# Multiplying two gate and up tiles, not one, in token halves across the end of cross-attention

**Profile.** How to read it: one execution, slowest core, us unless ns; L and a number is a source line. 1 busy time by engine, 2 the same in 40 slices (tenths; PEclk the granted TensorE clock), 3 DMA queues, 4 the chain that set the end, 5 groups by cost and what they waited for, 6 DMA issues and landing times.

```text
span 764.9 us, 11284 instructions
## 1 busy us (share of the span) xinstructions
PE 740.2 (97%) x3764; PEld 619.2 (81%) x3764; DVE 508.7 (67%) x669; ACT 387.0 (51%) x969; POOL 309.0 (40%) x334
## 2 busy tenths in 40 slices
PE   7999999999999999999999999999999969999994
PEld 6888888888888888888888888888888747888873
DVE  6457736864675577457836864675447877998897
ACT  3365536443553555265536443553566655656642
POOL 4352314322331432152314322331334543689886
PEclk9999999999999999999999999999999999999998
DMA  9412033212313040213023101303500002212102
GB/s 298 117 57 79 1 106 110 78 41 65 131 57 96 10 168 9 96 57 111 0 86 110 58 33 34 132 5 123 165 1 2 1 0 56 69 55 77 28 10 110
DMA packets 43807, 54.34 MB, mean 71 GB/s; under 512 B 7400, under 2 KB 26024, under 8 KB 43784
## 3 DMA queue, kind: packets, MB, share of 16 engines
q1 hardware_dynamic: 43784, 54.05, 21.9%
HBM read 43.16 MB, written 10.88 MB: 71 GB/s over the span
## 4 chain that ended last, share of the span: by engine, by line
PE 89%; DVE 4%; issue 2%; POOL 2%; ACT 1%; DMA 1%; POOLq 0%; SPq 0%; DVEq 0%; ACTq 0%
PE psum L439 20%; PE psum L441 20%; PE psum L440 20%; PE psum L566 7%; PE psum L628 5%; PE psum L629 5%; PE psum L575 3%; PE psum L650 2%; PE psum L651 2%; PE psum L445 1%; DVE stats L1096 1%; PE psum L459 1%; DMA xacc<-in_x 1%; DVE xacc L1212 1%; PE psum L544 0%
## 5 line engine op out<-in xcount | busy, mean ns | idle before, releaser
L1012 POOL TENSOR_TENSOR probs<-probs,rowinv 128x512 f32<-128x512 f32 x64 | 71.2, 1112 | 308.5 <-DVE rowinv L1241 308.5
L830 ACT ACTIVATE probs<-probs,negmax 128x128 f32<-128x128 f32 x256 | 99.8, 391 | 60.3 <-DVE negmax L1228 60.3
L439 PE MATMUL psum<-xt_hi,wq_hi 128*128 128x512 f32 x256 | 104.4, 408 | 0.0
L439 PE MATMUL psum<-wo_hi,at_hi 128*128 128x512 f32 x256 | 100.2, 391 | 0.5 <-DVE at_lo L1259 0.5
L823 ACT CAST pt_hi<-psum 128x512 fp32r<-128x512 f32 x64 | 37.6, 587 | 124.6 <-PE psum L575 124.6
L441 PE MATMUL psum<-xt_hi,wq_lo 128*128 128x512 f32 x256 | 100.2, 391 | 0.0
L440 PE MATMUL psum<-xt_lo,wq_hi 128*128 128x512 f32 x256 | 99.9, 390 | 0.0
L441 PE MATMUL psum<-wo_hi,at_lo 128*128 128x512 f32 x256 | 99.7, 389 | 0.0
L440 PE MATMUL psum<-wo_lo,at_hi 128*128 128x512 f32 x256 | 99.6, 389 | 0.0
L1259 DVE TENSOR_TENSOR at_lo<-psum,at_hi 128x512 fp32r<-128x512 f32 x64 | 44.1, 689 | 72.8 <-ACT at_hi L859 72.8
L734 ACT ACTIVATE qt<-psum 128x512 f32<-128x512 f32 x64 | 38.1, 595 | 75.7 <-PE psum L441 74.1
(11 more groups left out here) (136 smaller groups left out, 1641.6 us busy)
## 6 DMA issues: line engine op xcount, KB each, us to landing
wq_raw<-in_L_attn_w_q SPq DMA_DIRECT2D x8, 1024.0 KB, 5.4
wo_raw<-in_L_attn_w_o SPq DMA_DIRECT2D x8, 1024.0 KB, 7.7
unpacked_w<-u_q SPq DMA_DIRECT2D x8, 688.0 KB, 3.0
gw<-unpacked_w SPq DMA_DIRECT2D x20, 256.0 KB, 3.5
unpacked_w<-u_q SPq DMA_DIRECT2D x6, 512.0 KB, 2.6
u_q<-in_L_ffn_gate_qweight SPq DMA_DIRECT2D x8, 344.0 KB, 7.3
u_q<-in_L_ffn_up_qweight SPq DMA_DIRECT2D x8, 344.0 KB, 3.8
u_q<-in_L_ffn_down_qweight SPq DMA_DIRECT2D x10, 256.0 KB, 3.3
```

The lines of the kernel that those rows point to most:

```text
L439: pe.matmul(dst, a_hi, b_hi, start=start, stop=False)
L830: e = act.activation(probs[:, t % 2, j, :], probs[:, t % 2, j, :], ACT.Exp, bias=negmax[:, t % 2, j:j + 1], accum_out=rowsum[:, t % 2, j:j ...
L1012: pool.tensor_tensor(probs[:, t % 2], probs[:, t % 2], rowinv[:, t % 2, :].unsqueeze(2).to_broadcast([P, HG, P]), ALU.mult).then_inc(prob_ ...
```

**Starting point.**

| | us |
|---|---|
| median of three runs | 766.47 |
| lowest, highest | 765.67, 766.51 |
| the profiled execution's own time | 766.96 |
| its span in the profile | 764.9 |
| TensorE matmul busy in it | 740.2 (97%) |
| VectorE busy | 508.7 (67%) |
| ScalarE busy | 387.0 (51%) |
| GpSimd busy | 309.0 (40%) |

**Reference program.**

```python
x = x + attention(layernorm(x), w_q, w_k, w_v, w_o)         # causal, 32 heads, 8 groups
x = x + cross(ctx, ctx, layernorm(x))                       # softmax(query . ctx), per block
h = layernorm(x)
gate, up = h @ Wg, h @ Wu                                   # 512 x 1376, 4-bit, scale per 128 rows
x = x + (gate * sigmoid(gate) * up) @ Wd                    # 1376 x 512
```

**Patch.** The first two tiles, not one, are multiplied in token halves. In steps 10 to 13 TensorE makes four first-half parts in each step (before two): tile 0 in steps 10 and 11, tile 1 in steps 12 and 13. ScalarE's copies of tile 1's first chunk and VectorE's adds go into the steps with them: two adds in step 10, four in step 11, two in step 12, four in step 13 (before none, two, two, two). Behind the steps come tile 0's eight second-half parts and then tile 1's; tile 1 had whole parts there. `first_at` numbers these 32 half parts, and the counts of the waits follow from it.

```diff
+        AHEAD = 2 * GU
+        def first_at(n, k, h):
+            return h * AHEAD + n * GU + k
+        def window(n):
+            return n if n >= LAG else 0
...
-        FIRST_AT = {SLOTS + i: 2 * i for i in range(HC)}
+        FIRST_AT = {SLOTS + i: (i // 2, i % 2 * HC) for i in range(HC)}
...
-            def first_half(k, h):
+            def first_half(n, k, h):
                 if k >= HC:
-                    done, count = copied(0, h * GU + k - HC)
+                    done, count = copied(0, first_at(n, k - HC, h))
                     pe.wait_ge(done, count)
-                gate_up_half(0, k // 2, k % 2, k, h).then_inc(part_done, 1)
+                elif n:
+                    done, count = copied(0, first_at(n - 1, k + HC, h))
+                    pe.wait_ge(done, count)
+                gate_up_half(n, k // 2, k % 2, k, h).then_inc(part_done, 1)
...
-                    pe.wait_ge(ld_gu[0], TILE_LOADS)
-                for m in range(2):
-                    first_half(FIRST_AT[t] + m, 0)
+                n, k = FIRST_AT[t]
+                pe.wait_ge(ld_gu[n], TILE_LOADS)
+                for i in range(HC):
+                    first_half(n, k + i, 0)
                 turn_queries(t)
                 cross_output(t)
                 turn_third(t)
             pe.wait_ge(ln_lo[2], NB)
-            for k in range(GU):
-                first_half(k, 1)
-            for n in range(1, LAG):
-                for c in range(HC):
-                    gate_up(n, c, 0)
-                    gate_up(n, c, 1)
+            for n in range(LAG):
+                for k in range(GU):
+                    first_half(n, k, 1)
...
             for t in range(SLOTS, ALL_SLOTS):
                 cross_exp(t)
                 third_norm(t)
                 queries_out(t)
                 third(t)
+                n, k = FIRST_AT[t]
                 if t == SLOTS:
                     act.wait_ge(scales_ready, 3)
-                    first_first(0, 0)
-                    first_first(1, 0)
-            first_first(0, 1)
-            first_first(1, 1)
+                if k == 0:
+                    first_first(n, 0, 0)
+                    first_first(n, 1, 0)
+            for n in range(LAG):
+                first_first(n, 0, 1)
+                first_first(n, 1, 1)
...
                 third_second(t)
-                if t > SLOTS:
-                    first_add(t - SLOTS, 0, 0)
-                    first_add(t - SLOTS, 1, 0)
-            for c in range(1, HC):
-                first_add(c, 0, 1)
-                first_add(c, 1, 1)
+                n, k = FIRST_AT[t]
+                for c in (1,) if k == 0 else (2, 3):
+                    first_add(n, c, 0, 0)
+                    first_add(n, c, 1, 0)
+            for n in range(LAG):
+                for c in range(1, HC):
+                    first_add(n, c, 0, 1)
+                    first_add(n, c, 1, 1)
...
-            for n in range(1, NT):
+            for n in range(LAG, NT):
```

More of the change, by code:

```diff
@@ L266, in decoder_kernel @@
         LAST_WINDOW = NT + LAG - 2
+        AHEAD = 2 * GU
[3 more added lines that the diff above has]
+            return n if n >= LAG else 0
         def gu_at(n, k):
-            return GU_AT[k] if n >= LAG else k if n else GU + k
+            return GU_AT[k] if n >= LAG else first_at(n, k, 1)
         def d_at(c, j):
@@ L274, in length, with window_count @@
         def length(n):
-            return GU * (n < NT) + GU * (n == 0) + HC * (n >= LAG)
+            if n < LAG:
+                return NH * AHEAD if n == 0 else 0
+            return GU * (n < NT) + HC
         def part_count(n, k):
-            return sum(length(i) for i in range(n)) + k + 1
+            return sum(length(i) for i in range(window(n))) + k + 1
+        def window_count(n):
+            return part_count(n, length(window(n)) - 1)
         def by_act(n, k):
-            return k in (ACT_AT if LAG <= n < NT else (0, 1, GU, GU + 1) if n == 0 else (0, 1) if n < LAG else (0, 2))
+            return k % GU in (0, 1) if n < LAG else k in (ACT_AT if n < NT else (0, 2))
         def copied(n, k):
+            n = window(n)
             mine = by_act(n, k)
@@ L290, in part_ahead @@
         def part_ahead(n, k):
-            return (n, k - HC) if k >= HC else (n - 1, k - HC + length(n - 1))
-        FIRST_AT = {SLOTS + i: 2 * i for i in range(HC)}
+            if k >= HC:
+                return n, k - HC
+            n = window(n - 1)
+            return n, k - HC + length(n)
+        FIRST_AT = {SLOTS + i: (i // 2, i % 2 * HC) for i in range(HC)}
         def part(w, k):
@@ L416, in _ @@
                 if n < NT:
-                    sp.wait_ge(part_done, part_count(n - RING_GU, length(n - RING_GU) - 1))
+                    sp.wait_ge(part_done, window_count(n - RING_GU))
                     load_gate_up(n)
@@ L420, in _ @@
                 if RING_D <= c < NT:
-                    sp.wait_ge(part_done, part_count(c - RING_D + LAG, length(c - RING_D + LAG) - 1))
+                    sp.wait_ge(part_done, window_count(c - RING_D + LAG))
                     load_down(c)
@@ L880, in _, with first_first @@
             group(LAST, False)
-            def first_first(m, h):
+            def first_first(n, m, h):
                 cols = slice(h * HALF, (h + 1) * HALF)
-                act.wait_ge(part_done, h * GU + m + 1)
-                act.mul((f_g, f_u)[m][:, 0, cols], psum[:, 2 * m + h, :], gu_s[:, m, 0, 0:1]).then_inc(act_out, 1)
+                act.wait_ge(part_done, first_at(n, m, h) + 1)
+                act.mul((f_g, f_u)[m][:, n, cols], psum[:, 2 * m + h, :], gu_s[:, m, n, 0:1]).then_inc(act_out, 1)
             for t in range(SLOTS, ALL_SLOTS):
@@ L907, in inner_first @@
                 if n >= RING_I:
-                    act.wait_ge(part_done, part_count(n - RING_I + LAG, length(n - RING_I + LAG) - 1))
+                    act.wait_ge(part_done, window_count(n - RING_I + LAG))
                 act.copy(int_hi[0:w, n % RING_I], f_u[0:w, n % 2]).then_inc(inthi_ready, 1)
@@ L919, in _ @@
             for n in range(NT + LAG - 1):
-                if 1 <= n < NT:
-                    if n >= 2:
-                        act.wait_ge(intlo_ready, n - 1)
+                if LAG <= n < NT:
+                    act.wait_ge(intlo_ready, n - 1)
                     part_first(n, 0, f_g)
@@ L1277, in _, with first_add @@
             dve.tensor_copy(ident16[:], ident[:]).then_inc(scales_ready, 1)
-            def first_add(c, m, h):
+            def first_add(n, c, m, h):
                 k = 2 * c + m
                 cols = slice(h * HALF, (h + 1) * HALF)
-                dst = (f_g, f_u)[m][:, 0, cols]
-                dve.wait_ge(part_done, h * GU + k + 1)
-                done, count = copied(0, h * GU + k - 2)
+                dst = (f_g, f_u)[m][:, n, cols]
+                dve.wait_ge(part_done, first_at(n, k, h) + 1)
+                done, count = copied(0, first_at(n, k - 2, h))
                 dve.wait_ge(done, count)
-                dve.scalar_tensor_tensor(dst, psum[:, 2 * (k % HC) + h, :], gu_s[:, m, 0, c:c + 1], dst,
+                dve.scalar_tensor_tensor(dst, psum[:, 2 * (k % HC) + h, :], gu_s[:, m, n, c:c + 1], dst,
                                          ALU.mult, ALU.add).then_inc(dve_out, 1)
```

**Effect.** Change in run time: +0.91%.

The kernel after the change took 775.37 us (median of four runs, 774.33 to 775.97) against 766.49 us for the kernel before (765.67 to 770.61 in four runs). The ratio is 1.0091 with a 95% interval of 1.007 to 1.0113: slower, by 8.9 us between the medians. The ratio is estimated from the runs themselves and is not that of the two medians; by itself it stands for 7.0 us.

What follows compares the result with a forecast made beforehand. It took a chain of single steps, not TensorE's work, as the bound; 3.0 us on tile 2's first copy plus 0.4 us for the clock, over 766.49 us before, gave 769.9 us, range 767.4 to 772.0 us.

Steps and rivals of the forecast that it cites:

- The first step's two extra parts fit into TensorE's idle time: In the first of the four steps, two added half parts fit into the 2.35 us that TensorE stood idle.
- Two adds ahead of the maximum delay the last cross step by 1.3 us: In the first step, two VectorE adds precede the maximum begun at 621.25 us, so the last cross step slips 1.3 us.
- Turns behind waiting parts make the last ft_lo 5.4 us late, at 635.4 us: In steps three and four, block 6's and 7's turns wait; last ft_lo near 635.4 us, second halves 5.4 us later.
- 0.4 us had been allowed for the clock: In the four steps, longer TensorE idle time at a lower clock may add 0.4 us.
- tile 0's SiLU starts, at about 642.1 us, as soon as VectorE's adds are done: Behind the steps, after four first-half and six second-half VectorE adds, tile 0's SiLU moves from 637.14 to about 642.1 us.
- Product, int_hi and int_lo take what they took: Behind tile 0's SiLU, these keep their durations, so int_lo ends near 649.3 instead of 644.4 us.
- the windows behind give nothing back, and nothing is added there: In the windows after tile 2's first copy, TensorE is the bound, so nothing of the delay is given back.
- 3.0 us forecast on tile 2's first copy: ScalarE's first copy of tile 2 waits for int_lo, starting near 649.3 instead of 646.36 us, 3.0 us later.

**Why the prediction was wrong.**

The main cause of the loss is two places where an instruction that others depended on stood behind instructions that were waiting. TensorE took the turns of token blocks 6 and 7 (the transpositions from which ft_hi and ft_lo are written) only behind four parts each, which waited for banks, and ScalarE took tile 0's SiLU only behind tile 1's copies, which waited for TensorE. With the turns put ahead of the parts in the last two steps, the kernel took 771.42 us; with the SiLU put ahead of the copies, 771.8 us; with both, 768.32 us, beside 768.14 us for the kernel before on the same chip (ratio 1.0009, 0.9996 to 1.0023). After the change it had been 775.37 beside 766.49 us.

The forecast was 769.9 us, with 767.4 to 772.0 us as its range; it had the direction and the first of the two places, and left out the second and most of what the clock cost. Its steps:

- The first step's two extra parts fit into TensorE's idle time: right, the idle time fell from 2.35 to 1.42 us and the next turn stayed at 617.5 us.
- Two adds ahead of the maximum delay the last cross step by 1.3 us: right, it moved from 621.25 to 622.46 us.
- Turns behind waiting parts make the last ft_lo 5.4 us late, at 635.4 us: right in kind, it began at 636.53 us. With the turns ahead of the parts it began at 631.96 us. The 1.1 us too little are mostly the clock: most of the eight matmuls of step 12, the third of the four, ran at 0.43 us from start to start, at the lower of the two levels, and took from 627.98 to 631.3 us; with the SiLU alone moved they took 2.46 us at the full clock, and the last ft_lo began at 635.52 us, within 0.2 us of the forecast. Only 0.4 us had been allowed for the clock.
- **The step that failed: tile 0's SiLU starts, at about 642.1 us, as soon as VectorE's adds are done.** The adds it needed ended at 643.1 us, and it started at 645.32 us. ScalarE's program has tile 1's two second-half copies ahead of it, and these waited for TensorE; only behind them came the table load of 1.28 us, which in the kernel before was over (from 633.57 us) long before the SiLU could start. With the SiLU alone put ahead of the copies the load ran from 638.32 us inside an idle time, and the SiLU followed the add at once. This is worth 2.1 us. The Trainium skill (ScalarE: Activation LUTs, What ACT_TABLE_LOAD costs) puts the load at about 1.28 us and a drain of 1.38 us on top; the trace agrees with the load, and shows 1.32 us in all from the end of the copy to the SiLU.
- Product, int_hi and int_lo take what they took: right, 7.1 us against 7.2 us.
- **A second, smaller miss: the windows behind give nothing back, and nothing is added there.** They gave nothing back, but the 3.63 us that TensorE waited ahead of the first down part let its clock fall, and that cost 1.6 us more. The granted clock was 0.79 from 654 to 662 us. In the run with the SiLU moved the wait was 0.59 us, and the clock stayed at 1.00. The Trainium skill (TensorE: Matmul & The Clock Gate, Part 1: The HAM clock gate) has the engine at 1.2 or 2.4 GHz and nothing between by this gate; the rows behind this wait agree, with spacings near 0.43 and near 0.23 us and hardly one between.

Put together: 3.0 us forecast on tile 2's first copy, 1.1 us from the later ft_lo and 2.1 us from ScalarE's order come to 6.2 us where 6.1 us were measured (652.46 against 646.36 us), and the clock makes it 7.7 us at tile 3's window, against 3.4 us forecast in all.

With both orders mended the kernel is level with the one before, not ahead of it, and packing has a price of its own: with tile 0's eight parts alone packed into two steps, and tile 1 left whole, the kernel took 771.37 us, 1.0044 times the kernel before. There the last ft_lo was 1.9 us late, because block 6's ft_lo stood behind four VectorE adds, and so it was with both orders mended. What makes up for it there was not measured apart. The work moved ahead is one candidate and the clock another: from 631 to 637 us the granted clock was 0.76 in the kernel before, and 1.00 with both orders mended.

**What to carry to other kernels.**

Idle time of one engine is no room for more work if the engine runs in order: ask of each instruction that is put into a gap what it waits for, and what stands behind it. When work of a later tile is moved ahead, go through the program of every engine that follows it, evicting engines too, and put whatever ends an earlier tile's chain (here a turn and a SiLU with its table load) ahead of the later tile's instructions. A wait of some microseconds on TensorE can be paid a second time, in matmuls at the lower clock behind it: here 3.63 us of waiting cost 1.6 us more.

**What was not expected of the hardware.**

The clock behind a wait was not the same each time. After the change and with the SiLU alone moved, TensorE waited 2.62 us ahead of the parts of step 12, on the same instructions; after the change most of the eight matmuls then ran at 0.43 us from start to start, with the SiLU moved they ran at the full clock. With one profile of each, this says only that it can go either way.

Matmuls at the full granted clock were not equally fast either. The busy times of one stretch of the kernel after the change:

```profile
662.00:735.00 73.00, 73.00 (x321) 59.90 (x320) 65.03 (x54) 42.92 (x41) 61.19 (x26) 1.00 0.21 60
```

The same stretch of the kernel with the turn ahead of the parts:

```profile
662.00:735.00 73.00, 73.00 (x314) 59.15 (x313) 64.02 (x53) 40.90 (x39) 61.92 (x26) 1.00 0.18 50
```

TensorE is busy throughout in both, with a granted clock of 1.00, and gets through 321 and 314 matmuls, 2.2% apart; the run with tile 0 alone packed has 315. From start to start that is 0.229 us in the first, and 0.233 us in the other two, which had kept to 0.229 us up to about 650 us. Why is open. It is why the experiments are compared by the starts of single instructions up to tile 3's window, where the slower pace has hardly begun, and only then by their times.
